# Attention scores as four row tiles, projection two sequences ahead, and the diagonal correction on VectorE

## The edit

The scores read the rotated B and C straight from `R`, one head to a row tile of 32 partitions and to a PSUM bank of its own; the padded copy and ACT's four copies for it are gone, and `R` is double. The B and C projection, its rotation and the GpSimd combination run two sequences ahead of the scores, in the banks that the scores use too. The diagonal term goes into `E` in eight VectorE instructions, in place of GpSimd's two multiplies and two subtractions. ACT, not VectorE, writes the normalised rows, straight into `hid`. TensorE sums the expert counts, so `positions` has three steps in place of seven, and rows are scattered two steps behind in place of three. At the start, the filler of the scatter area has a tile of its own and four of its transfers go early; two bias splits move from before the loop into it. In the diff, waits and unchanged lines are partly left out.

```diff
@@ GpSimd
             def distances(b):
-                for j in range(2):
...
-                    gp.tensor_tensor(DI0[:, j, :, :], ident[:, :].rearrange("p (o t) -> p o t", o=1).broadcast_to([P, H, P]),
-                                     nratio[:, bass.ds(2 * b + j, 1), :].rearrange("p o h -> p h o").broadcast_to([P, H, P]),
-                                     ALU.mult).then_inc(s_di, 1)
...
-            def diagonal(b):
-                pool.wait_ge(s_E, 8 * b + 8)
-                pool.wait_ge(s_di, 2 * b + 2)
-                for j in range(2):
-                    gp.tensor_tensor(E[:, :, 2 * j, :], E[:, :, 2 * j, :], DI0[:, j, :, :],
-                                     ALU.subtract).then_inc(s_Em, 1)
             def step(k):
                 if live(k, -1):
                     rms_rows(k - 1)
                 if live(k, 1):
-                    rotate(k + 1)
+                    distances(k + 1)
                 if live(k, -1):
                     ln_rows(k - 1)
-                if live(k, 1):
-                    distances(k + 1)
-                if live(k, 1):
-                    diagonal(k + 1)
+                if live(k, 2):
+                    rotate(k + 2)
                 if live(k, -1):
                     low_part(k - 1)
-                if live(k, -3):
-                    route_rows(k - 3)
+                if live(k, -2):
+                    route_rows(k - 2)
@@ ScalarE
-            ac.mul(b2p[0:1, :, :], b2a[0:1, :, :], WS).then_inc(s_b2, 1)
-            ac.mul(b2h[32:33, :, :], b2a[32:33, :, :], WS).then_inc(s_b2, 1)
+            def bias_high():
...
-            def mask(b):
...
-                for h in range(H):
-                    rows = slice(HALF * h, HALF * h + HALF)
-                    ac.copy(Bm[rows, h, :, :], R[rows, 0:2, :]).then_inc(s_bm, 1)
+            def normal_rows(b):
+                act.wait_ge(s_nmr, b + 1)
+                for j in range(2):
+                    ac.activation(hid[:, 2 * b + j, 0:P], x1p[:, j, :], ACT.Identity, scale=rstd[:, j:j + 1],
+                                  bias=nmr[:, j:j + 1]).then_inc(s_x1, 1)
@@ VectorE
             def weigh(b):
-                dve.wait_ge(s_S, b + 1)
-                dve.wait_ge(s_Em, 2 * b + 2)
+                dve.wait_ge(s_S, 4 * b + 4)
+                dve.wait_ge(s_Em, EM * b + EM)
...
-            def norm_out(b):
...
-                    v.tensor_scalar(x1[:, j, :], x1p[:, j, :], mv[:, j, 0:1], rstd[:, j:j + 1],
-                                    ALU.subtract, ALU.mult).then_inc(s_x1, 1)
+            def shift_rows(b):
                 dve.wait_ge(s_rstd, 2 * b + 2)
+                v.scalar_tensor_tensor(out=nmr[:, :], in0=mv[:, :, 0], scalar=-1.0, in1=rstd[:, :],
+                                       op0=ALU.mult, op1=ALU.mult).then_inc(s_nmr, 1)
+            def diagonal(b):
+                for h in range(H):
+                    for j in range(2):
+                        dve.wait_ge(s_E, 8 * b + 2 * h + j + 1)
+                        e = E[:, h, 2 * j, :]
+                        v.scalar_tensor_tensor(out=e, in0=ident[:, :], scalar=nratio[:, 2 * b + j, h:h + 1], in1=e,
+                                               op0=ALU.mult, op1=ALU.add).then_inc(s_Em, 1)
             def step(k):
-                if live(k, 1):
-                    turn(k + 1)
...
                 if live(k, 0):
                     weigh(k)
-                if live(k, -3):
-                    positions(k - 3)
                 if live(k, 1):
                     gate(k + 1, 0)
                 if live(k, -1):
                     norm(k - 1)
+                if live(k, 2):
+                    turn(k + 2)
                 if live(k, -1):
-                    norm_out(k - 1)
-                if live(k, -3):
-                    give_positions(k - 3)
+                    shift_rows(k - 1)
                 if live(k, -2):
                     choose(k - 2)
+                if live(k, -2):
+                    positions(k - 2)
                 if live(k, 0):
                     gated(k)
                 if live(k, 1):
                     gate(k + 1, 1)
+                if live(k, 1):
+                    diagonal(k + 1)
                 if live(k, 0) or k == NE:
                     split_low(k)
@@ TensorE
             def scores(b):
...
-                for h in range(H):
-                    for e in range(2):
-                        te.matmul(S0b[:, h, :], Bm[:, h, e, 0:P], R[:, 2 + e, :], start=(e == 0), stop=(e == 1))
...
+                for e in range(2):
+                    for h in range(H):
+                        k = slice(HALF * h, HALF * h + HALF)
+                        te.matmul(Sb[:, h, 0:L], R[k, b % 2, e, 0:P], R[k, b % 2, 2 + e, :], start=(e == 0), stop=(e == 1),
+                                  tile_position=(HALF * h, 0))
...
```

More of the change, by code:

```diff
@@ L48 @@
 EARLY = 1
-NSEL, NPOS = 15, 7
+NSEL, NPOS, EM = 15, 3, 8
 RW = P + 4
@@ L129, in build @@
         rstd = sb("rstd", [P, 2])
-        x1 = sb("x1", [P, 2, P])
+        nmr = sb("nmr", [P, 2])
+        spare = sb("spare", [P, 1])
         x1Tb = sb("x1Tb", [P, L])
@@ L146, in build @@
         below = sb("below", [P, P])
-        cnt = sb("cnt", [P, 2, NE])
+        before = sb("before", [P, NT + 1, NE])
         part0 = sb("part0", [P, NE])
-        pos = sb("pos", [P, 2, NE])
         pq = sb("pq", [P, 2, 2, NE])
@@ L194, in build @@
                for tab in (cosT, sinT) for q in range(2)]
-        filler = rows[:, :, :, :, :].rearrange("p a b c f -> p (a b c) f")[:, 0:FILL, :]
+        filler = sb("filler", [P, FILL, RW])
         Db = [reg[:, q * 4 * L:(q + 1) * 4 * L].rearrange("p (h a t) -> p h a t", h=H, a=2) for reg in (cum, dt) for q in range(2)]
@@ L201, in build @@
         Zb = ps[:, 0, :]
-        BCb = ps[:, 1:3, :].rearrange("p a b -> p (a b)").rearrange("p (f t) -> p f t", t=L)
-        S0b = ps[:, 3:5, :].rearrange("p a b -> p (a b)").rearrange("p (h t) -> p h t", t=L)
-        S1b = ps[:, 5, :].rearrange("p (h t) -> p h t", t=P)
+        Rb = ps[:, 1, :]
+        BCb = ps[:, 2:6, 0:L]
+        Sb = ps[:, 2:6, 0:3 * P]
         Yb = ps[:, 6, :].rearrange("p (j f) -> p j f", j=2)
         Mb = ps[:, 7, :]
[L207 to L212, removed]
+        Hb = ps[:, 2:6, :]
+        Ob = [ps[:, q, 0:2 * P].rearrange("p (s d) -> p s d", s=2) for q in (0, 6)]
+        Tb = [ps[:, q, :] for q in (7, 1)]
+        dtP = ps[:, 0, 0:NT * H].rearrange("p (n h) -> p n h", h=H)
+        cumP = ps[:, 1, 0:NT * H].rearrange("p (n h) -> p n h", h=H)
+        gP = ps[:, 1, NT * H:2 * NT * H].rearrange("p (n h) -> p n h", h=H)
+        cumT = ps[0:NT * H, 1, 2 * P:3 * P]
+        TP = [ps[:, q, :] for q in (6, 7, 0, 1)]
         s_hid = [sem(f"s_hid{q}") for q in range(4)]
@@ L286, in build @@
         s_pos = sem("s_pos")
-        s_xg = sem("s_xg")
+        s_xg = [sem(f"s_xg{q}") for q in range(4)]
         s_tb = sem("s_tb")
@@ L344, in load_cum @@
                              cd[8 * b:8 * b + 8, :].rearrange("(o r) t -> o (r t)", o=1).broadcast_to([P, 4 * L])).then_inc(s_D[b % 4], 16)
+            for q in range(4):
+                sp.wait_ge(s_hid[q], 16)
+            sp.wait_ge(s_w, 16)
+            sp.wait_ge(s_fr, 2)
+            xf = xg.rearrange("(q p n) f -> q p n f", p=P, n=FILL)
+            for q in range(4):
+                sp.dma_start(xf[q], filler[:, :, :]).then_inc(s_fill, 16)
             sp.wait_ge(s_cumR, 1)
@@ L354, in _ @@
             load_cum(3)
[L355 to L358, removed]
+            for q in range(4, NROW // (P * FILL)):
+                sp.dma_start(xf[q], filler[:, :, :]).then_inc(s_fill, 16)
             for e in range(2, NE + 1):
@@ L368, in _ @@
             sp.wait_ge(s_tb, 13)
-            sp.wait_ge(s_xg, 64 * NSEQ)
+            for q in range(4):
+                sp.wait_ge(s_xg[q], 64 * (NSEQ // 4))
             load_rows(0, 0)
@@ L416, in _ @@
             gp.memset(epsl[:, :], LN_EPS).then_inc(s_cst, 1)
-            gp.memset(filler, 0.0).then_inc(s_fr, 1)
+            gp.memset(filler[:, :, :], 0.0).then_inc(s_fr, 1)
             pool.wait_ge(s_fr, 1)
             gp.memset(filler[:, :, P:RW], float(2 * T)).then_inc(s_fr, 1)
-            gp.memset(Bm[:, :, :, :], 0.0).then_inc(s_cst, 1)
+            gp.memset(before[:, 0, :], 0.0).then_inc(s_cst, 1)
             gp.memset(below[:, :], 1.0).then_inc(s_cst, 1)
@@ L429, in _ @@
                     allow_small_or_imprecise_dtypes=True).then_inc(s_cst, 1)
-            gp.iota(cnt[:, 0, :], pattern=[[T, NE]], base=0, channel_multiplier=0,
+            gp.iota(before[0:1, 0, :], pattern=[[T, NE]], base=0, channel_multiplier=0,
                     allow_small_or_imprecise_dtypes=True).then_inc(s_cst, 1)
@@ L510, in low_part @@
                 gp.tensor_tensor(x1l[:, bass.ts(b, L)], x1Tb[:, :], x1h[:, bass.ts(b, L)], ALU.subtract).then_inc(s_x1l, 1)
[L512 to L517, removed]
             def route_rows(b):
+                if b == 0:
```

(153 more changed lines are left out.)

190 lines of the change are left out of this document (67 added, 123 removed).

## The program it belongs to

```python
# mixer: 4 heads, state 64, rotary angles from the running sum of dt
proj = hidden @ W_in                     # z, xr, Bm, Cm, dt
dt = softplus(proj[..., -4:] + dt_bias);  alpha = exp(-dt * exp(A_log))
beta, gamma = 0.5 * dt * alpha, 0.5 * dt
Bm, Cm = rope(Bm, theta), rope(Cm, theta)     # theta = cumsum(dt) * inv_freq
h = alpha*h + beta * Bprev (x) xprev + gamma * B (x) x;   y = C . h
y = y * silu(z);  y = y / rms(y) * norm_weight;  x = layernorm(hidden + y @ W_out)
# experts: top 2 of 8 with renormalised weights, and one shared expert
out = gelu(x @ shared_w1 + b) @ shared_w2 + b + sum_e combine[:, e] * expert_e(x)
return layernorm(x + out)
```

## Where the time went without the edit

| what | value |
|---|---|
| time, median of 3 | 339.9 us (338.02 to 339.95) |
| profiled execution: its time, its span | 341.79 us, 339.9 us |
| busy, share of the span: PE, DVE, POOL, ACT | 75%, 69%, 57%, 54% |
| chain that ended last: PE, POOL, issue, DVE | 37%, 22%, 15%, 13% |
| mean granted clock of TensorE | 0.868 of full speed |

### Profiler output for the unedited kernel

How to read it: one execution, slowest core, us unless ns; L and a number is a source line. 1 busy time by engine, 2 the same in 40 slices (tenths; PEclk the granted TensorE clock), 3 DMA queues, 4 the chain that set the end, 5 groups by cost and what they waited for, 6 DMA issues and landing times.

```text
span 339.9 us, 6777 instructions
## 1 busy us (share of the span) xinstructions
PE 256.4 (75%) x2033; PEld 219.3 (65%) x2033; DVE 234.3 (69%) x617; ACT 183.7 (54%) x464; POOL 194.2 (57%) x236
## 2 busy tenths in 40 slices
PE   3886098989877959879495658099999999999100
PEld 3874076878765848668384546088888888899100
DVE  0137433785898959698784869858777777878590
ACT  2125963665735437282551646046776767675453
POOL 8142426557664895868774766301565656564281
PEclk9999587999997987959787576769999999999955
DMA  7006799903030200203020011101222222210613
GB/s 208 0 2 187 215 418 412 355 11 123 2 123 0 81 16 18 78 0 94 4 70 24 32 34 39 59 17 50 74 76 71 71 65 85 69 29 17 232 32 93
DMA packets 22038, 30.45 MB, mean 90 GB/s; under 512 B 2960, under 2 KB 16983, under 8 KB 22004
## 3 DMA queue, kind: packets, MB, share of 16 engines
q1 hardware_dynamic: 18800, 25.04, 22.3%
q0 software_dynamic: 2496, 4.27, 3.8%
q10 hardware_dynamic: 708, 0.72, 0.7%
HBM read 15.88 MB, written 15.04 MB: 91 GB/s over the span
## 4 chain that ended last, share of the span: by engine, by line
PE 37%; POOL 22%; issue 15%; DVE 13%; DMA 5%; ACT 5%; SPq 0%; POOLq 0%; ACTq 0%; DVEq 0%
POOL routed_rows L529 7%; PE ps L1391 4%; POOL E L489 3%; PE ps L1390 3%; PE ps L1232 3%; PE ps L1392 3%; PE ps L1334 3%; POOL DI L472 3%; PE ps L1335 3%; PE ps L1336 3%; PE ps L1247 3%; PE ps L1180 2%; POOL routed_results L553 2%; DMA cosT<-routed_results 2%; PE ps L1351 2%
## 5 line engine op out<-in xcount | busy, mean ns | idle before, releaser
L553 POOL DMA_INDIRECT routed_results<-cum,idall x46 | 47.7, 1037 | 47.7 <-ACT cum L741 39.6
L1391 PE MATMUL ps<-w2p,U 128*128 (+1 forms) x248 | 49.1, 225 | 0.1
L1390 PE MATMUL ps<-w2p,V 128*128 (+1 forms) x248 | 48.8, 224 | 0.0
L1392 PE MATMUL ps<-w2p,U 128*128 (+1 forms) x248 | 48.5, 222 | 0.0
L1043 DVE TENSOR_TENSOR V<-dt,U 128x512 f16<-128x512 f32 x62 | 43.1, 696 | 2.1
L489 POOL TENSOR_TENSOR E<-E,DI 128x512 f32<-128x512 f32 x16 | 22.3, 1416 | 33.7 <-ACT E L644 33.7
L1041 DVE CAST U<-dt 128x512 f16<-128x512 f32 x62 | 27.4, 442 | 19.4 <-PE ps L1392 17.5
L529 POOL DMA_INDIRECT routed_rows<-rows,posu x32 | 31.8, 994 | 10.0 <-issue 7.3
L733 ACT ACTIVATE dt<-ps,bcur 128x256 f32<-128x256 f32 x92 | 36.2, 483 | 0.4 <-PE ps L1336 0.4
L1232 PE MATMUL ps<-R,Bm 128*128 128x256 f32 x128 | 31.0, 397 | 0.0
L636 ACT COPY Bm<-R 32x512 f32<-32x512 f32 x32 | 19.7, 615 | 19.6 <-POOL R L463 19.0
(11 more groups left out here) (225 smaller groups left out, 733.0 us busy)
## 6 DMA issues: line engine op xcount, KB each, us to landing
routed_rows<-rows SPq DMA_DIRECT2D x13, 660.0 KB, 12.3
cum<-routed_rows SPq DMA_DIRECT2D x23, 132.0 KB
w1r<-in_w SPq DMA_DIRECT2D x9, 256.0 KB
w2r<-in_w SPq DMA_DIRECT2D x9, 256.0 KB
cum<-cum_rows SPq DMA_DIRECT2D x4, 512.0 KB, 6.1
dt<-cum_rows SPq DMA_DIRECT2D x4, 512.0 KB, 6.3
hid<-in_hidden SPq DMA_DIRECT2D x4, 256.0 KB, 5.5
cosT<-routed_results SPq DMA_DIRECT2D x2, 512.0 KB, 6.2
```

The costliest lines, as they stand in the source:

```text
L553: gp.indirect_dma_start(out=yk, out_offset=bass.IndirectOffsetOnAxis(ap=idall[:, r, s:s + 1], axis=0), in_=yr[:, r % 4, s, :], in_offset=None,
L1390: te.matmul(to, gl[:, par, c0:c0 + P], w2e[:, f, 0, :], start=False, stop=False)
L1391: te.matmul(to, gh[:, par, c0:c0 + P], w2e[:, f, 1, :], start=False, stop=False)
L1392: m = te.matmul(to, gh[:, par, c0:c0 + P], w2e[:, f, 0, :], start=False, stop=(f == FC - 1))
```

## Timing with the edit

The kernel now needs 3.5% less time.

The changed kernel takes 327.1 us (median of 4, 325.8 to 328.9) against 339.0 us before (now the median of four runs, one more than in the table above): a ratio of 0.965, with a 95% interval of 0.961 to 0.969. The forecast was 321 us. The profiled executions lie on the outer sides of their medians (spans 339.9 us before, 324.0 us after), so the 15.9 us between the two traces are more than the 11.9 us between the medians.

What follows compares the result with a forecast made beforehand. The prediction took GpSimd to bound the old steps and VectorE the new; 14 us from routed steps, about 4 at the start and about 3 in the last step, less 2 for waits, gave 321 us, range 311 to 331.

Steps and rivals of the forecast that it cites:

- most of 5 us of scores: In each steady step, the change takes from TensorE most of 5 us of score work.
- The step of 17.5 us: The new steady step: VectorE near 16 us, with a bubble or two for the rank and the row norms.
- VectorE's work: In each steady step: loses 2 x 1.07 and about 1.5 us, gains 2.8 us of diagonal steps, stays near 16 us.
- VectorE becomes the limit: In the new steady steps, VectorE at near 16 us sets the pace, with GpSimd left some 12 us.
- The sum: Five steps with routing save about 2.8 us each, 14 us; with the other savings 21 us, less 2 us for waits.
- The start: Before the first scores, the bias splits (2 x 1.15 us) and one projection leave the chain, about 4 us saved.
- The last step: In the last step (23.3 us), one sequence less is scattered before the last row norms, about 3 us saved.
- The strongest way to lose: Diagonal steps wait for GpSimd's memory accesses, cost 0.7 us each; the step grows to 21.5 us, giving about 344 us.
- the new waits in the shared banks: Waits added where banks are shared, put at 2 us and taken off the 21 us saved.
- The experts' part and the end: The routed expert blocks are bound by TensorE and stay; they only start earlier.

## Looking back

### Why the prediction was nearly right, and where its terms were off

**What the gain is.** In the routed steps of the kernel before, GpSimd's order set the pace: two diagonal multiplies (2.0 us), masks, a wait of 3.3 us for ACT's exponentials, two subtractions (2.95 us), then the scatter. The main cause of the shorter steps is that the diagonal left this chain: with the diagonal alone put back on GpSimd the new kernel rose from 327.1 to 332.0 us and its routed steps from 17.6 to 19.6 us, against 19.5 us before the change. Alone it does not give the whole step: with the diagonal alone moved to VectorE the old kernel fell from 339.6 to 332.3 us, but its routed steps only from 19.5 to 18.7 us; the rest needs the new order too. The other part of the gain is the earlier start: the first weighing comes 5.6 us sooner, and that stays when the diagonal goes back.

**What holds the gain up.** The prediction called most of 5 us of scores saved on TensorE and gave that no price. With everything changed but the diagonal, the row tiles left the routed steps at 19.6 us; yet the new order depends on them: it puts the scores behind the ranking, and with zero-padded scores in the new order the kernel took 340.4 us, as long as before the change. The scores then took 8.2 us, at 0.65 of full speed, where the row tiles take 2.9 us, and the weighing waited 4.3 us for them.

**The step of 17.5 us** was right as a mean (17.6 us), and partly by luck. The three routed steps that also rotate a later sequence took 18.5 us on the mean, 1.2 us less than before. The last, which has no rotation left because that work now runs two sequences ahead, took 15.1 us against 19.1. So 4.0 of the 7.6 us lie in that one step, and the forecast had no term for it.

**VectorE's work**, put at about 16 us a step, was 16.3 us in the steps with a rotation, 11.5 us in the last and 15.1 us on the mean, the largest of any engine. That sum came out because errors offset each other. The eight diagonal instructions cost 2.18 us together and not 2.8. Two weight splits that the forecast did not name fell from 1.73 and 1.75 us beside GpSimd's subtractions to 0.69 us each. Two small instructions of the expert choice, which now run beside GpSimd's rotation, rose from 0.46 to 2.17 us together. That VectorE becomes the limit is right only in part: leaving out the diagonal, 2.2 us a step, shortened the last routed step by 2.1 us but the three with a rotation by 0.7 us each, and their chain runs through three engines (ranking, scatter, row norms, rotation, choice). That kernel took 310.2 us, 17 us less, but most of what its trace shows of this lies ahead of the routed steps.

**The sum was too large: 14 us for five routed steps measured 7.6 us.** The term multiplied 2.8 us by five. There are only four intervals between the fourth and the eighth weighing, and the first of them took 18.3 us before, not 20.3, so the old mean was 19.5 us. The gain is 4 times 1.9 us.

**The start: 4 us forecast, 5.6 us measured, 1.2 us given back.** The forecast took the bias splits and one projection out of the chain before the first scores, and those do start at 41.2 us instead of 46.6. The three steps from the first weighing to the fourth were then 1.2 us longer together. In the first of them TensorE was granted 0.58 of full speed (between its two levels, 1.2 and 2.4 GHz), and the step took 16.9 us. In the run with the row norms moved ahead of the scatter, the same stretch was granted full speed and took 12.0 us (start:end, length, busy time and instructions of PE, PEld, VectorE, ACT and GpSimd, granted clock, DMA share, GB/s; first the changed kernel):

```profile
46.27:63.17 16.90, 15.00 (x77) 11.69 (x78) 9.43 (x18) 6.43 (x18) 4.37 (x5) 0.58 0.46 187
...
45.73:57.70 11.97, 9.64 (x80) 7.56 (x80) 9.56 (x19) 6.43 (x18) 4.50 (x5) 1.00 0.78 311
```

TensorE was idle for 3.4 us ahead of the second projection in both, and both ran the first scores at 0.50 of full speed; why the clock rose again in one of them only is not shown.

**The last step: 3 us forecast, 0.7 us measured.** The forecast said that one sequence less is scattered ahead of the last row norms. One scatter block still stands there: GpSimd runs it from 175.8 to 181.4 us, and VectorE waits 4.5 us for the norms. Moving the first norm ahead of the scatter gave 329.8 us, no gain, since the next norm instruction then waited 4.1 us behind the same scatter.

**The strongest way to lose**, diagonal steps held up by GpSimd, happened once: the first eight, beside GpSimd's rotation and masks, took 4.42 us. Later ones do not meet it. Of the new waits in the shared banks, put at 2 us, the trace shows TensorE idle for 6.9 us in all until a weighing freed the bank of a projection, 1.5 us of it in the routed steps; how much of that lengthened the kernel is not shown. The experts' part and the end, taken as fixed, were 3.2 us shorter in the profiled run, but the same code took 116.4 to 119.4 us in the changed kernel and its variants, so this is about what runs of that code differ by.

What stays open: how the last 17.6 us divide. Taking 2.2 us from VectorE freed 1.0 us of a routed step, ranking a sequence one step later freed 0.45 us (322.4 us in all); both together were not tried. No run put the row tiles alone, or the earlier projection alone, into the old kernel.

### What to carry to other kernels

When an engine's elementwise work leaves the loop's chain, the gain ends at the next path, so price that path too (here VectorE at 15 to 16 us and the ranking chain), and count the steps that really run at the old pace. Compare step by step and not by the mean alone: here the last of four steps gave more than half of their gain. A change that reorders a queue and a change that shortens the reordered work may only pay together: test each by undoing it in the new kernel, not just by adding it to the old one. A wait behind a long block in an in-order queue moves to the next instruction of that queue unless all that the others need goes ahead of the block.

### What the runs showed of the hardware

Two small VectorE instructions with two SBUF inputs took longer beside GpSimd's rotation; the one-input reduction between it and them did not. In the timeline of the changed kernel, a step with the rotation of a later sequence and, below the second dots, the step that has none:

```profile
137.50 1.26 POOL L464 TENSOR_TENSOR R<-U,V 128x512 f32<-128x512 f32 x1 [1.38 <-DVE V L837]
137.61 0.17 DVE L888 TENSOR_REDUCE rr<-lg 128x2 f32<-128x16 f32 x1
...
137.81 0.98 DVE L890 TENSOR_TENSOR dall<-lg,rr 128x16 f32<-128x16 f32 x1
138.72 1.26 POOL L465 TENSOR_TENSOR R<-V,U 128x512 f32<-128x512 f32 x1
...
138.83 1.19 DVE L893 SCALAR_TENSOR_TENSOR q<-dall,im 128x16 f32<-128x16 f32 x1
...
155.02 0.17 DVE L890 TENSOR_TENSOR dall<-lg,rr 128x16 f32<-128x16 f32 x1
155.23 0.17 DVE L893 SCALAR_TENSOR_TENSOR q<-dall,im 128x16 f32<-128x16 f32 x1
```

Each of the two ends where a GpSimd instruction ends, and takes 1.0 to 1.2 us instead of 0.17. That is 1.8 us of each routed step with a rotation; the step without one took 15.1 us. The Trainium skill, page "SBUF — State Buffer", section "SBUF: two separate sides", says that VectorE and GpSimd share a port pair under an exclusive lock, and that a VectorE instruction takes part in it when it has two SBUF inputs and GpSimd reads SBUF. The trace agrees: 0.98 us for the two-input subtraction and 0.17 us for the reduction beside the same rotation.

Larger instructions show it too. VectorE's two weight splits, in the kernel before beside GpSimd's two diagonal subtractions, and in the changed kernel without them (VectorE and GpSimd alone):

```profile
151.11 2.95 POOL L489 TENSOR_TENSOR E<-E,DI 128x512 f32<-128x512 f32 x2 [3.34 <-ACT E L644]
151.19 1.73 DVE L990 SCALAR_TENSOR_TENSOR sc<-w1r,sc 128x512 f16<-128x512 f32 x1
152.85 1.75 DVE L992 SCALAR_TENSOR_TENSOR w2p<-w2r,w2p 128x512 f16<-128x512 f32 x1
...
147.72 0.69 DVE L939 SCALAR_TENSOR_TENSOR sc<-w1r,sc 128x512 f16<-128x512 f32 x1
148.32 0.69 DVE L941 SCALAR_TENSOR_TENSOR w2p<-w2r,w2p 128x512 f16<-128x512 f32 x1
```

With the diagonal alone moved off GpSimd in the old kernel they took 0.69 us each as well, and in the new kernel with the subtractions back on GpSimd, but at another time, 0.68 and 0.69 us. So it is the running beside them that costs: 2.1 us of VectorE's time in each routed step.

The scores in row tiles depend on the granted clock. In the routed step they took 2.9 us at 0.50 of full speed (1.2 GHz); the ranking ahead of them had left TensorE idle for 3.7 us, waiting for the choice. In the run with the row norms moved ahead of the scatter, the scores of the second sequence ran at full speed (2.4 GHz):

```profile
53.08 1.15 PE L1179 MATMUL ps<-R 32*128 32x256 f32 x16
54.04 0.62 PE L1184 MATMUL ps<-R 32*128 32x128 f32 x16
```

That is 1.6 us from first to last against 5.25 us for the padded scores at full speed before the change (3.45 and 1.80 us in its chain), a factor of 3.3. The Trainium skill, page "TensorE: Matmul & The Clock Gate", section "Measured speedup vs the span model", gives 3.07 for four row tiles of 512 columns; these tiles have 256 and 128 columns and agree roughly.
